# A graph layer whose gathers come from DRAM: every 24th chunk's rows are pulled by TensorE from the table in SBUF instead, and the linear sum keeps one PSUM bank

## The edit

In each layer, chunks 28, 52, ..., 316 (13 of 333) are not gathered by DMA. Their 128 source indices, held as one row for each such chunk, are spread over the partitions by one product; VectorE compares them with the node numbers, five comparisons of 4 tiles x 128 edges, which gives the transposed one-hots of 20 node tiles; TensorE multiplies each with that tile of the table that lies in SBUF (`ln_rows`, `h_rows`), one product of 512 columns in each of 20 steps, into one PSUM bank; ScalarE copies the sum into the chunk's ring slot. The bank comes from the linear sums, which keep one instead of two: a tile's products now wait until the tile before has been read from it.

```diff
+PERIOD = 24
+PEC = list(range(28, NCH - 8, PERIOD))
+NPE = len(PEC)
+SRCAT = [c - 25 for c in PEC]
+HOTB = 4
+HOTN = NT // HOTB
+HOTS = 4
+HOTAT = [[c + 1 + HOTB * j for j in range(HOTN)] for c in SRCAT]
+PULLAT = [[c + 4 + b for b in range(NT)] for c in SRCAT]
+PUTAT = [c - 1 for c in PEC]
+SHIFT = 1250.0
...
+def fetched(g):
+    return 16 * sum(1 for k in range(g % GR, g + 1, GR) if k % NCH not in PEC)
...
-        plin = [ctx.enter_context(nc.psum_tensor(f"plin{i}", [P, 512], F32)) for i in range(2)]
+        plin = ctx.enter_context(nc.psum_tensor("plin", [P, 512], F32))
+        pull = ctx.enter_context(nc.psum_tensor("pull", [P, 512], F32))
         ptr = ctx.enter_context(nc.psum_tensor("ptr", [P, 512], F32))
         ppat = ctx.enter_context(nc.psum_tensor("ppat", [P, 512], F32))
         phi = ctx.enter_context(nc.psum_tensor("phi", [P, 512], F32))
         pattern = ppat[:, 0:SC]
+        psrc = ppat[:, P:P + EC]
...
+            first = (PEC[0] - PERIOD + 1) * EC
+            eng.dma_start(src_i[0:NPE, :], src[first:first + PERIOD * EC * NPE].rearrange(
+                "(i e) -> i e", e=PERIOD * EC)[:, (PERIOD - 1) * EC:PERIOD * EC]).then_inc(src_in, 16)
...
+            eng.iota(nodes_i[:, :], pattern=[[P, NT]], base=-int(SHIFT), channel_multiplier=1).then_inc(consts, 1)
...
+                        if c in PEC:
+                            continue
...
-                acc = plin[t % 2]
+                acc = plin
...
-                    eng.activation(plin[t % 2][0:m, D:2 * D], xfr[0:m, t, :], ACT.Copy).then_inc(xf_copy, 1)
+                    take_phi(xh_lo, t + 1)
+                    eng.activation(phi[0:m, 0:D], xfr[0:m, t, :], ACT.Copy).then_inc(phi_full, 1)
...
+            def put_rows(L, i):
+                g = L * NCH + PEC[i]
+                eng.wait_ge(hot_used, HOTN * (L * NPE + i + 1))
+                if g >= GR:
+                    eng.wait_ge(chunk_mm, g - GR + 1)
+                eng.activation(gath[g % GR], pull[:, :], ACT.Copy).then_inc(rows_put, 1)
...
+                        if c in PUTAT:
+                            put_rows(L, at(PUTAT, c))
...
+            def spread_src(L, i):
+                n = L * NPE + i
+                if n > 0:
+                    eng.wait_ge(hot_ready, HOTN * n)
+                eng.wait_ge(onehot_ready, L * NBAT + min(SRCAT[i] // OB + NOB, NBAT))
+                eng.matmul(psrc, ident16[0:NPE, i:i + 1].to_broadcast([NPE, P]), srcrow[0:NPE, :],
+                           start=True, stop=True).then_inc(src_full, 1)
+
+            def pull_rows(L, i, b):
+                rows, m = ln_rows if L == 0 else h_rows, rows_of(b)
+                n = HOTN * (L * NPE + i) + b // HOTB
+                if b % HOTB == 0:
+                    eng.wait_ge(hot_ready, n + 1)
+                if b == 0 and n > 0:
+                    eng.wait_ge(rows_put, L * NPE + i)
+                ins = eng.matmul(pull[:, :], hots[0:m, n % HOTS, b % HOTB, :], rows[0:m, b, :], start=(b == 0),
+                                 stop=(b == NT - 1))
+                if b % HOTB == HOTB - 1:
+                    ins.then_inc(hot_used, 1)
...
-                            if 2 <= T < NT + 2:
-                                eng.wait_ge(h_lo, T - 1)
-                            elif T >= NT + 2:
-                                eng.wait_ge(tail, TAIL_N * (t - 2) + 1)
-                                eng.wait_ge(xh_lo, t - 1)
+                            if 1 <= T <= NT:
+                                eng.wait_ge(h_lo, T)
+                            elif T > NT:
+                                eng.wait_ge(tail, TAIL_N * (t - 1) + 1)
...
+                            if c in PEC:
+                                eng.wait_ge(rows_put, L * NPE + PEC.index(c) + 1)
+                            else:
+                                eng.wait_ge(gathered[s], fetched(g))
...
+                        if c in SRCAT:
+                            i = at(SRCAT, c)
+                            spread_src(L, i)
+                        for i in range(NPE):
+                            if c in PULLAT[i]:
+                                pull_rows(L, i, at(PULLAT[i], c))
...
+            eng.wait_ge(src_in, 16)
+            eng.tensor_scalar(srcrow[0:NPE, :], src_i[0:NPE, :], SHIFT, None, ALU.subtract).then_inc(src_ready, 1)
...
+            def one_hot_rows(L, i, j):
+                n = HOTN * (L * NPE + i) + j
+                if n >= HOTS:
+                    eng.wait_ge(hot_used, n - HOTS + 1)
+                if j == 0:
+                    eng.wait_ge(src_full, L * NPE + i + 1)
+                eng.tensor_tensor(hots[:, n % HOTS, :, :],
+                                  psrc.rearrange("p (a e) -> p a e", a=1).to_broadcast([P, HOTB, EC]),
+                                  nodes[:, HOTB * j:HOTB * (j + 1)].rearrange("p (b a) -> p b a", a=1).to_broadcast(
+                                      [P, HOTB, EC]), ALU.is_equal).then_inc(hot_ready, 1)
...
+                            if c in HOTAT[i]:
+                                one_hot_rows(L, i, at(HOTAT[i], c))
```

More of the change, by code:

```diff
@@ L49 @@
 NOB = 3
+NBAT = -(-NCH // OB)
 GC = 16
@@ L96, with fast_use @@
 CONV2 = [SPLITAT[3 + i // 3] + 6 + 3 * (i % 3) for i in range(CONV)]
-PTR_SELF = [(SELFAT[_t], "self", _t) for _t in range(NT)]
-PTR_BOTH = sorted(PTR_SELF + [(XFAT[_t], "xf", _t) for _t in range(NT)])
+PERIOD = 24
[9 more added lines that the diff above has]
+SHIFT = 1250.0
+PTR_USES = [sorted([(SELFAT[_t], "self", _t) for _t in range(NT)] + (
+    [(XFAT[_t], "xf", _t) for _t in range(NT)] if _L else [])) for _L in range(2)]
 def at(table, c):
     return table.index(c) if c in table else None
[L105 to L110, removed]
+def fast_use(L, step, kind, i):
+    return L * len(PTR_USES[0]) + PTR_USES[L].index((step, kind, i))
 def fast_earlier(use):
-    earlier = [kind for _, kind, _ in PTR_BOTH[:max(use - NT, 0)]]
-    return min(use, NT) + earlier.count("self"), earlier.count("xf")
+    earlier = [kind for _, kind, _ in (PTR_USES[0] + PTR_USES[1])[:use]]
+    return earlier.count("self"), earlier.count("xf")
+def fetched(g):
+    return 16 * sum(1 for k in range(g % GR, g + 1, GR) if k % NCH not in PEC)
 def general_self_use(L, t):
@@ L162, in program @@
         base_row = sb("base_row", [1, ROWS * P], I32)
-        gb = sb("gb", [1, 2, D])
+        nodes = sb("nodes", [P, NT])
+        srcrow = sb("srcrow", [P, EC], F16)
+        hots = sb("hots", [P, HOTS, HOTB, EC], F16)
         gb16 = sb("gb16", [1, 2, 2, D], F16)
@@ L169, in program @@
         colsum = sb("colsum", [P, KT, 2, NT])
+        gb = selfT[0:1, :, :, :].rearrange("p a k n -> p (a k n)").bitcast(F32).rearrange("p (l d) -> p l d", l=2)
+        src_i = xh[:, 0, 0:2 * EC].bitcast(I32)
+        nodes_i = xh[:, 1, 0:2 * NT].bitcast(I32)
         gath = [ring[:, i * 2 * D:(i + 1) * 2 * D] for i in range(GR)]
@@ L186, in program @@
         pattern = ppat[:, 0:SC]
+        psrc = ppat[:, P:P + EC]
         pbase = phi
         banks4 = [*pchunk, ppat]
-        ybank = [*plin, ptr, phi]
+        ybank = [plin, pull, ptr, phi]
         edges_in = [sem(f"edges_in{a}") for a in range(3)]
@@ L237, in program @@
         tail = sem("tail")
-        xf_copy = sem("xf_copy")
+        src_in = sem("src_in")
+        src_ready = sem("src_ready")
+        src_full = sem("src_full")
+        hot_ready = sem("hot_ready")
+        hot_used = sem("hot_used")
+        rows_put = sem("rows_put")
         xh_hi = sem("xh_hi")
@@ L654, in _ @@
                             t = at(SELFAT, c)
-                            keep_self(L, t, fast_self_use(L, t))
+                            keep_self(L, t, fast_use(L, c, "self", t))
                         if c in SPLITAT:
@@ L672, in _ @@
                             t = at(XFAT, c)
-                            keep_xfT(t, fast_xf_use(t))
+                            keep_xfT(t, fast_use(1, c, "xf", t))
             with eng.Else():
@@ L729, in _ @@
         def _(eng):
-            eng.wait_ge(consts, 4)
+            eng.wait_ge(consts, 5)
             eng.wait_ge(rows_ready, 1)
@@ L738, in _ @@
             for j in range(ROWS):
-                ins = eng.transpose(plin[0][0:1, j * P:(j + 1) * P], emin[:, j:j + 1], ident[:, :])
+                ins = eng.transpose(plin[0:1, j * P:(j + 1) * P], emin[:, j:j + 1], ident[:, :])
             ins.then_inc(rows_turned, 1)
@@ L743, in _ @@
             eng.wait_ge(edges_ready, 1)
+            eng.wait_ge(src_ready, 2)
             bad = eng.value_load(order_bad, min_val=0, max_val=1)
@@ L765, in products @@
                 b = T % 2
-                acc = plin[b][0:m, 0:D]
+                acc = plin[0:m, 0:D]
                 for k in range(k0, k1):
@@ L812, in _ @@
                             s = g % GR
-                            hot = onehot[:, (L * (-(-NCH // OB)) + c // OB) % NOB, c % OB, :]
-                            eng.wait_ge(gathered[s], 16 * (g // GR + 1))
```

(33 more changed lines are left out.)

## The computation

```python
def _rgcn_layer(x, W, self_w, b, src, dst, edge_type, num_nodes):
    xW = jnp.einsum('ni,rio->rno', x, W)
    msg = xW[edge_type, src]
    agg = jax.ops.segment_sum(msg, dst, num_segments=num_nodes)
    return agg + x @ self_w + b

h = jax.nn.relu(_rgcn_layer(_layernorm(x), W1, self_w1, b1, src, dst, edge_type, 2500))
x = x + _rgcn_layer(h, W2, self_w2, b2, src, dst, edge_type, 2500)
# then: layer norm, a mixture of 8 experts (256 -> 512 -> 256, gelu) with top-2 routing on the mean row,
# its layer norm, and the sum with x
```

## The kernel as it stood

| what | value |
| --- | --- |
| time, median of 3 runs | 1056.58 us (1055.48 to 1057.93) |
| the profiled execution: its time, its span | 1054.14 us, 1052.3 us |
| PE busy | 684.7 us (65%) |
| DVE busy | 623.3 us (59%) |
| ACT busy | 400.3 us (38%) |
| POOL (GpSimd) busy | 720.0 us (68%) |
| mean granted clock of TensorE | 0.78 |
| chain that ended last, largest shares | POOL 33%, PE 28%, DMA 19%, issue 13% |

### Profiler output for the unedited kernel

One profiled execution on the slowest core, in us unless ns is written; L12 is line 12 of the kernel. 1 busy time (PEld: TensorE's weight loads), 2 busy tenths in 40 slices (PEclk: granted clock), 3 DMA queues, 4 the chain that ended last, 5 costly groups with the idle time before them and its releaser, 6 DMA issues.

```text
span 1052.3 us, 17595 instructions
## 1 busy us (share of the span) xinstructions
PE 684.7 (65%) x5881; PEld 487.0 (46%) x5881; DVE 623.3 (59%) x1668; ACT 400.3 (38%) x709; POOL 720.0 (68%) x769
## 2 busy tenths in 40 slices
PE   0137666776667666773666776667666776759995
PEld 0025544554445444552444554445544554526675
DVE  6656465654455555542466665666666666549896
ACT  5344245533333333322234443344334432355540
POOL 4477777777777777745777777777777777128670
PEclk9998876687667877786576678667776687769998
DMA  4654334333433333322333333333333333120001
GB/s 127 220 170 133 111 110 115 111 111 111 116 111 110 111 114 110 109 74 74 106 105 104 105 106 105 106 106 106 106 106 105 106 106 106 28 93 1 21 26 53
DMA packets 51564, 106.65 MB, mean 101 GB/s; under 512 B 11981, under 2 KB 30156, under 8 KB 51468
## 3 DMA queue, kind: packets, MB, share of 16 engines
q0 software_dynamic: 31968, 87.34, 29.0%
q1 hardware_dynamic: 17972, 16.60, 4.9%
q10 hardware_dynamic: 1528, 1.51, 0.4%
HBM read 97.72 MB, written 7.68 MB: 100 GB/s over the span
## 4 chain that ended last, share of the span: by engine, by line
POOL 33%; PE 28%; DMA 19%; issue 13%; DVE 5%; SPq 1%; ACT 0%; DVEq 0%; POOLq 0%
POOL ring L514 33%; PE plin L791 10%; DMA ring<-lnx,idx 10%; DMA ring<-h,idx 7%; PE pchunk L820 5%; PE plin L784 3%; PE pchunk L886 3%; PE plin L903 2%; PE plin L779 1%; PE phi L903 1%; PE ptr L903 1%; PE ppat L886 1%; DMA xs<-in_x 1%; DMA ring<-in_L_ffn_b 1%; DVE ln_cols L949 1%
## 5 line engine op out<-in xcount | busy, mean ns | idle before, releaser
L820 PE MATMUL pchunk<-onehot,ring 128*128 128x96 f16 x2664 | 280.4, 242 | 302.2 <-DMA ring<-lnx,idx 151.5
L1115 DVE TENSOR_TENSOR agg<-agg,pchunk 128x192 f32 x666 | 235.1, 353 | 303.3 <-PE pchunk L820 273.6
L514 POOL DMA_INDIRECT ring<-h,idx x333 | 317.2, 953 | 121.0 <-issue 89.0
L514 POOL DMA_INDIRECT ring<-lnx,idx x333 | 317.4, 953 | 109.4 <-issue 81.7
L820 PEld LDWEIGHTS pchunk<-onehot,ring 128*128 128x128 f16 x2664 | 188.3, 115 | 406.8 <-DMA ring<-lnx,idx 198.1
L791 PE MATMUL plin<-W,stage 128*128 128x256 f16 (+1 forms) x1920 | 296.8, 300 | 0.0
L791 PEld LDWEIGHTS plin<-W,stage 128*128 128x128 f16 (+1 forms) x1920 | 194.9, 109 | 30.9
L1045 DVE TENSOR_TENSOR stage<-phi,stage 128x512 f16<-128x512 f32 x152 | 104.7, 689 | 60.2 <-ACT phi L605 58.6
L605 ACT ACTIVATE phi<-agg 128x512 f32<-128x512 f32 x152 | 90.0, 592 | 97.7 <-DVE stage L1045 97.7
L600 ACT ACTIVATE stage<-agg 128x1024 f16<-128x1024 f32 (+1 forms) x80 | 82.2, 1030 | 41.1 <-DVE agg L1115 41.1
L593 ACT ACTIVATE selfT<-ptr 128x512 f16<-128x512 f32 (+1 forms) x40 | 23.4, 586 | 192.5 <-PE ptr L759 192.5
(11 more groups left out here) (159 smaller groups left out, 572.4 us busy)
## 6 DMA issues: line engine op xcount, KB each, us to landing
ring<-lnx,idx POOLq DMA_INDIRECT x333, 2.8
ring<-h,idx POOLq DMA_INDIRECT x333, 2.8
turned<-in_L_gnn_W SPq DMA_DIRECT2D x2, 2048.0 KB, 10.2
h<-h_rows SPq DMA_DIRECT2D x19, 128.0 KB
out_rows<-ring SPq DMA_DIRECT2D x19, 128.0 KB, 2.5
lnx<-ln_rows SPq DMA_DIRECT2D x2, 1024.0 KB
xs<-in_x ACTq DMA_DIRECT2D x2, 512.0 KB, 5.1
xs<-in_x SPq DMA_DIRECT2D x2, 512.0 KB, 9.1
```

The source lines that it names most:

```text
L514: eng.indirect_dma_start(out=gath[g % GR], out_offset=None, in_=table[L][:, :], in_offset=bass.IndirectOffsetOnAxis(ap=idx[:, c:c + 1], ax ...
L820: ins = eng.matmul(pchunk[g % SR][:, h * SC:(h + 1) * SC], gath[s][:, part * D + h * P:part * D + (h + 1) * P], hot, start=(part == 0), st ...
L1115: eng.tensor_tensor(to, to, pchunk[g % SR][:, 0:KT * SC].rearrange("p (h r n) -> p h r n", h=KT, r=R), ALU.add).then_inc(chunk_add, 1)
```

## A guess before measuring

The prediction took GpSimd's gathers to bound both layers: 1056.6 us before, less 32.7 for 26 gathers, plus 4.5 for layer ends, start and backlogs, gives about 1028.5 us, range 1022 to 1043.

## Timing with the edit

The edit saved 3.0% of the run time.

The changed kernel takes 1023.56 us (median of 4 runs, 1022.47 to 1025.51), the kernel before 1056.03 us (median of 4, 1053.82 to 1057.93): 32.5 us less, a ratio of 0.970 (95% interval 0.969 to 0.971). By the interval that is 30.3 to 32.8 us. The profiled execution of after was the slowest of its four (1025.51 us, span 1023.7 us), that of before a quick one (1054.14 us, span 1052.3 us), so the two traces stand only 28.6 us apart; what follows from them is where the time went, and the sizes under 2 us are read with care.

What follows compares the result with a forecast made beforehand.

Steps and rivals of the forecast that it cites:

- GpSimd's pace: Both layers: GpSimd sets the pace, about 1.26 us per chunk; 26 gathers dropped give back 32.7 us.
- The side costs: Whole kernel: waits at both layers' ends, the start and backlogs add 4.5 us against the gain.
- the start: Kernel start: a small load to wait for and two small operations cost about 1 us.
- The single bank's waits: Each layer's end: the last tile waits for the one linear bank, 1.4 us, and 0.6 us in layer two.
- The 1.5 us for backlogs: Allowance of 1.5 us for backlogs, though the ring of 16 slots should keep short ones from GpSimd.
- The products of 512 columns fit: TensorE, layers: 520 added products, 4.3 us per pulled chunk at the higher clock, fit into 8.7 us idle of 28.9.
- the uncertain point, the clock: TensorE, layers: products fit closely if the granted clock stays near 0.75, easily if denser work raises it.
- The strongest way to the other side: Layers: lower clock, pulls overfill TensorE, ring runs full; 2 us more per 24 chunks, some 1080 us; slower 0.07.
- VectorE has some 37% idle: VectorE, layers: 130 comparisons of about 0.69 us, 3.5 us in 28.9, fit into some 37% idle.

## Review

### Why the prediction was right, and where its sizes were off

- The main cause is GpSimd's pace. It starts a gather every 1.257 to 1.259 us in both layers, before and after, and the change takes 26 gathers from it: 26 x 1.258 = 32.7 us forecast. With the gathers left out and nothing in their place the kernel took 1023.4 us against 1055.4, 32.0 us less; the change itself took 32.5 us less. With the gathers issued all the same, beside all of the pulled work, nothing of the gain was left (1057.3 us). With 12 gathers pulled instead of 26 it was 12.4 us less. What sets the 1.258 us itself isn't shown: no run changes a gather's rows or bytes. The DMA engines were busy for 0.37 to 0.39 of the time, and the pace was the same at 106 GB/s (layer 2) and 111 GB/s (layer 1).
- The side costs were put at 4.5 us, and that term was too large: with all the added work and no gather saved they measured 1.9 us (0.7 to 2.7). That is 2.6 of the 4.9 us by which 1028.5 missed 1023.6; 0.6 is the kernel before, 1056.0 in the comparison instead of 1056.6; the other 1.7 us are inside the intervals of these measurements. Of their parts, the start got 0.88 us (1 forecast): VectorE idles 0.92 us for the small load of source rows and then spends 0.42 us on it, and with that load taken out the first gather starts at 42.82 us, as before. The single bank's waits are 1.33 us in layer 1 and 0.52 us in layer 2, 1.4 and 0.6 forecast; the bank alone changed the time by 0.8 us (0.7 less to 1.4 more), so the 2 us forecast for it stand in the traces and not in the time. The 1.5 us for backlogs had no counterpart: the gathers take 401.6 us per layer with pulls and 401.3 to 401.8 without.
- The products of 512 columns fit, as forecast, and the uncertain point, the clock, went the good way. The granted clock rose from 0.75 to 0.88 in 600 to 700 us of layer 2, so a larger share of the time stood at the higher of the two levels (1.2 and 2.4 GHz). The Trainium skill says in "TensorE: Matmul & The Clock Gate", section "What's actually happening", that "activity releases the throttle"; the traces agree, with 0.75, 0.88 and 0.98 in that stretch for no pulls, pulls and doubled pulls. The gain doesn't come from the clock: where it stayed at 0.77, with the gathers left out and no pulls, the kernel was as fast. Whether the pulls would have fitted at 0.75 no run shows.
- The strongest way to the other side, TensorE filling up until the ring is full, didn't happen with one product per step. Its price, 2 us more per 24 chunks and some 1080 us in the end, was summed wrong: with 13 to 14 such stretches in each of two layers that is 52 to 56 us more, about 1110 us; 1080 is what one layer alone would give. With each pulled product issued twice a loss came: the kernel took 14 us more than the change (16 us more in layer 2 and behind it, less 1.6 us won between the layers). The ring did run full, with GpSimd idle for up to 1.37 us ahead of a gather, but otherwise than forecast: the clock was high (0.98), TensorE was busy for 83 of 100 us, and most of the rest it spent waiting for VectorE's additions (26.4 us in 310) and for ScalarE's copies of the pulled rows (11.4 us). TensorE's products and these waits together set the pace there.
- "VectorE has some 37% idle" was true before and too comfortable a reading. After, VectorE is 77.5% busy in the same stretch, and in layer 2 TensorE waits for its additions about as long as for gathers (26.5 against 18.4 us between 540 and 850 us, 27.7 against 31.0 over the whole layer; before it was 0.3 against 101.5 between 560 and 880 us). Ring slots hid those waits from GpSimd.

### What to carry to other kernels

Where one engine issues at a fixed pace and never waits for another, count its instructions: each one removed gives back its whole period (busy time plus the idle that always comes with it, here 0.953 + 0.30 us), and work moved to engines that follow costs little (here 1.9 us for 520 products and 130 comparisons) while a buffer covers their bursts. Price the fixed costs at the stages' ends apart, by the waits that end there, and check the margin by doubling the moved work. In this kernel, with TensorE's part of it doubled, one layer took it for nothing and the other lost 16 us. Look then at what the engine still waits for, and not only at its busy share.

### What the runs showed of the hardware

- An indirect gather of 128 rows of 1 KB keeps GpSimd busy for a mean of 953 to 955 ns, with 0.30 us of idle ahead of it, in all seven kernels and at every load of the other engines seen here. The exceptions are few: the first gather of layer 1 (1.20 us), the wait for the table ahead of each layer's first, single gathers up to 1.12 us, and 15 longer idle times with doubled pulls. The Trainium skill, "GPSIMD Engine Reference", section "Key points", calls GpSimd the only option for indirect gathers, and here every gather runs on it; the pace can then be relieved by fewer gathers.
- The idle of 0.30 us is put down to the chunk products in 68 cases and to nothing in 179 in the change's layer 2 (540 to 850 us), at the same length. So a releaser named beside an idle time that doesn't vary doesn't show that the engine waited for it. Only with doubled pulls did the idle time grow, to 1.37 us at the most.
- The same 48 products at the end of layer 1 took 5.89 to 7.41 us in seven kernels. The longer they took, the lower the granted clock over them: 0.93 with 5.89 us, 0.86 with 6.30, 0.73 with 7.41. None stands at 1.00, so each ran in part at the lower of the two levels. A difference of a microsecond at such a place, between two single traces, says nothing of the change.
